# Toeplitz lower halves copied on chip by GpSimd, and carried states multiplied in two 64-row products

### Which function is being tuned?

```python
xn = _layernorm(x, axis=-1)
# a causal convolution of each channel d over its sequence of 4096, by a kernel k[d, t] that is a
# sum of 16 decaying exponentials, plus a residual
q = 1.0 - sigmoid(delta) * sigmoid(alpha)
k = einsum('dnl,dn->dl', sigmoid(delta) * beta * exp(t * log(q)), gamma * scale)
s = irfft(rfft(xn^T, 2l) * rfft(k, 2l))[..., :l]^T + xn * omega
# a mixture of 8 experts, the two best of each row
gate_logits = xf @ Wg.T + bg                       # top 2, softmax
g = silu(sum over the two experts of gate_w * (xf @ We[e].T + be[e]))
return x + s * g
```

### What was edited?

The lower left quarter of a Toeplitz tile equals its upper right quarter. The kernel after reads only the upper half from DRAM; GpSimd copies the quarter to the lower lanes once the transfer has landed (`low_half`), and TensorE waits for that copy (`t_low`) instead of for the transfer. GpSimd is in order: it deals two scatters behind each copy of groups 15 to 46, where it issued them eight at a time before. The states of channels 0 to 3 of a group lie on lanes 0 to 63 and those of channels 4 to 7 on lanes 64 to 127, so the carried states go through two products of 64 rows and 256 columns into two neighbouring banks, and the masked right side that VectorE writes has half the elements. The rest of the diff moves PSUM banks: one bank for the transposed powers, a pair of banks for each group's result.

```diff
+HC = GC // 2
+HP = P // 2
...
-        maskcq = sb("maskcq", [P, NG, GC])
+        maskcq = sb("maskcq", [P, NG, HC])
...
-        bank = [ctx.enter_context(nc.psum_tensor(f"bank{i}", [P, D], f32)) for i in range(8)]
+        bank = [ctx.enter_context(nc.psum_tensor(f"bank{i}", [P, D], f32)) for i in range(4)]
+        ypair = [ctx.enter_context(nc.psum_tensor(f"pair{b}", [P, 2, D], f32)) for b in range(2)]
+        bank += [ypair[b][:, r] for b in range(2) for r in range(2)]
...
         def toeplitz_in(eng, g, b):
 
-            eng.dma_start(TT[b][0:P // 2], kr_top[:, bass.ds(g * GC, GC), :]).then_inc(t_in[b], 16)
-            eng.dma_start(TT[b][P // 2:P, :, 0:P // 2], kr_low[:, bass.ds(g * GC, GC), :]).then_inc(t_in[b], 16)
+            eng.dma_start(TT[b][0:HP], kr_top[:, bass.ds(g * GC, GC), :]).then_inc(t_in[b], 16)
+
+        def landed(eng, g, k, i):
+
+            if isinstance(g, int) and g < LG0 * 4:
+                eng.wait_ge(t_in[g % 3], g // 3 * 16 + 16)
+                return TT[g % 3]
+            eng.wait_ge(t_in[k], i * 16 + (16 * (LG0 * 4 // 3 - LG0 + 1) if k < 3 else 16 * (1 - LG0)))
+            return TT[k]
...
-            for g in range(0, XD, 2):
-                x_copy(g)
-
+            def low_half(g, k, i):
+
+                tile = landed(pool, g, k, i)
+                pool.drain()
+                G_.tensor_copy(tile[HP:P, :, 0:HP], tile[0:HP, :, HP:P]).then_inc(t_low, 1)
+                pool.drain()
+
+            for g in range(XD + 3):
+                if g < XD and g % 2 == 0:
+                    x_copy(g)
+                low_half(g, g % 4, g // 4)
             pool.wait_ge(slot_ready, 1)
-            G_.memset(TT[3][:, :, P // 2:P], 0.0).then_inc(t_zero, 1)
-            for i in range(NT // 8):
-                need(pool, sc_done, i * 128)
-                then_dma(i)
-                for k in range(8):
-                    scatter(i * 8 + k)
+            G_.memset(TT[3][:, :, HP:P], 0.0).then_inc(t_zero, 1)
+            for g in range(XD + 3, NG):
+                low_half(g, g % 4, g // 4)
+                n = (g - XD - 3) * 2
+                if n < NT:
+                    need(pool, sc_done, (n - 8) * 16)
+                    then_dma(n // 2 % 8)
+                    for k in range(2):
+                        scatter(n + k)
             pool.wait_ge(sc_done, 16 * NT)
...
                 V_.tensor_tensor(
-                    rhs2[:, b].rearrange("p d (s t) -> p d s t", s=NB),
+                    rhs2[:, b, 0:HC].rearrange("p d (s t) -> p d s t", s=NB),
                     maskcq[:, bass.ds(g, 1), :].rearrange("p o d -> p (o d)").unsqueeze(2).unsqueeze(3)
-                    .to_broadcast([P, GC, NB, TPB]),
-                    SC[:, b, :, 0:TPB].unsqueeze(1).to_broadcast([P, GC, NB, TPB]), ALU.mult
+                    .to_broadcast([P, HC, NB, TPB]),
+                    SC[:, b, :, 0:TPB].unsqueeze(1).to_broadcast([P, HC, NB, TPB]), ALU.mult
                 ).then_inc(rhs2_ready, 1)
...
-                nc.tensor.transpose(bank[k % 2][:, 0:P], Rg[:, k], ident).then_inc(vt_done, 1)
+                nc.tensor.transpose(bank[0][:, 0:P], Rg[:, k], ident).then_inc(vt_done, 1)
...
             def within(g, k, i):
 
-                if isinstance(g, int) and g < LG0 * 4:
-                    tile = TT[g % 3]
-                    pe.wait_ge(t_in[g % 3], g // 3 * 32 + 32)
-                else:
-                    tile = TT[k]
-                    pe.wait_ge(t_in[k], i * 32 + (96 if k < 3 else -160))
+                tile = TT[g % 3] if isinstance(g, int) and g < LG0 * 4 else TT[k]
+                pe.wait_ge(t_low, g + 1)
                 need(pe, o_ev, g - 1)
                 for c in range(GC):
+                    if isinstance(g, int) and g == 1 and c == HC:
+                        pe.wait_ge(lg_used, 1)
+                    at = c % HC * NT
                     for h in range(P // CT):
-                        last = nc.tensor.matmul(bank[4 + k % 2][CT * h:CT * h + CT, c * NT:(c + 1) * NT],
+                        last = nc.tensor.matmul(bank[4 + k % 2 * 2 + c // HC][CT * h:CT * h + CT, at:at + NT],
                                                 tile[:, c, CT * h:CT * h + CT], Xg[:, k % 2, c],
-                                                start=(c == 0), stop=False)
+                                                start=(c % HC == 0), stop=False)
                 last.then_inc(t_done, 1)
 
             def before(g, k):
 
                 pe.wait_ge(rhs2_ready, g + 1)
-                nc.tensor.matmul(bank[4 + k % 2][:, :], Rg[:, k], rhs2[:, k % 2].rearrange("p d t -> p (d t)"),
-                                 start=False, stop=True).then_inc(s2_done, 1)
+                for r in range(2):
+                    rows = slice(HP * r, HP * r + HP)
+                    last = nc.tensor.matmul(bank[4 + k % 2 * 2 + r][:, 0:HC * NT], Rg[rows, k],
+                                            rhs2[rows, k % 2, 0:HC].rearrange("p d t -> p (d t)"),
+                                            start=False, stop=True)
+                last.then_inc(s2_done, 1)
```

More of the change, by code:

```diff
@@ L37 @@
 EPS = 1e-5
-C_ID, C_TRI, C_MASK, C_DESC, C_PAIR, C_DA, C_DB, C_ONE, C_E0, C_E1, C_IOTA, C_SUM = (
-    0, 128, 256, 264, 272, 300, 328, 356, 357, 358, 359, 360)
-NCST = 392
+C_ID, C_TRI, C_MASK, C_DESC, C_PAIR, C_DA, C_DB, C_ONE, C_E0, C_E1, C_IOTA, C_SUM, C_HALF = (
+    0, 128, 256, 264, 272, 300, 328, 356, 357, 358, 359, 360, 392)
+NCST = 396
 MW = 32
@@ L145, in program @@
         TB = RT[:, 0:NX * TF].rearrange("p (i f) -> p i f", f=TF)
-        bank = [ctx.enter_context(nc.psum_tensor(f"bank{i}", [P, D], f32)) for i in range(8)]
-        pLG = bank[6][:, :].rearrange("p (t e) -> p t e", e=NE)
+        bank = [ctx.enter_context(nc.psum_tensor(f"bank{i}", [P, D], f32)) for i in range(4)]
+        ypair = [ctx.enter_context(nc.psum_tensor(f"pair{b}", [P, 2, D], f32)) for b in range(2)]
+        bank += [ypair[b][:, r] for b in range(2) for r in range(2)]
+        pLG = bank[7][:, :].rearrange("p (t e) -> p t e", e=NE)
         s_par, s_coef = sem("s_par"), sem("s_coef")
@@ L156, in program @@
         kz_out = sem("kz_out")
-        lg_ev, lg_done = sem("lg_ev"), sem("lg_done")
+        lg_ev, lg_done, lg_used = sem("lg_ev"), sem("lg_done"), sem("lg_used")
         w_in, w_free = [sem("w_in0"), sem("w_in1")], sem("w_free")
@@ L181, in program @@
         t_in = [sem(f"t_in{b}") for b in range(4)]
-        t_done, s2_done, o_ev = sem("t_done"), sem("s2_done"), sem("o_ev")
+        t_low, t_done, s2_done, o_ev = sem("t_low"), sem("t_done"), sem("s2_done"), sem("o_ev")
         s_out = [sem(f"s_out{q}") for q in range(NQ)]
@@ L205, in group_of @@
             return XN[:, bass.ds(g // GPQ, 1), :, bass.ds(g % GPQ * GC, GC)].rearrange("p o t d -> p d (o t)")
-        kr_top = bass.AP(kr.tensor, 0, [[1, P // 2], [2 * P, D], [1, P]])
-        kr_low = bass.AP(kr.tensor, P // 2, [[1, P // 2], [2 * P, D], [1, P // 2]])
+        kr_top = bass.AP(kr.tensor, 0, [[1, HP], [2 * P, D], [1, P]])
         def toeplitz_in(eng, g, b):
-            eng.dma_start(TT[b][0:P // 2], kr_top[:, bass.ds(g * GC, GC), :]).then_inc(t_in[b], 16)
-            eng.dma_start(TT[b][P // 2:P, :, 0:P // 2], kr_low[:, bass.ds(g * GC, GC), :]).then_inc(t_in[b], 16)
+            eng.dma_start(TT[b][0:HP], kr_top[:, bass.ds(g * GC, GC), :]).then_inc(t_in[b], 16)
[5 more added lines that the diff above has]
+            return TT[k]
         def need(eng, semaphore, value):
@@ L376, in _ @@
             G_.tensor_tensor(cmask, mask, PW[:, 2].unsqueeze(2).to_broadcast([P, NG, GC]), ALU.mult)
-            G_.tensor_tensor(maskcq[:], mask, PW[:, 3].unsqueeze(2).to_broadcast([P, NG, GC]), ALU.mult)
+            G_.tensor_tensor(maskcq[:], col(C_HALF, HC).unsqueeze(1).to_broadcast([P, NG, HC]),
+                             PW[:, 3].unsqueeze(2).to_broadcast([P, NG, HC]), ALU.mult)
             pool.drain()
@@ L570, in v_out @@
                     nc.scalar.activation(V[:, b, o].rearrange("p (h r) -> p h r", r=2 * NS)[:, :, half],
-                                         bank[b][:, 0:P].rearrange("p (h r) -> p h r", r=2 * NS)[:, :, half],
+                                         bank[0][:, 0:P].rearrange("p (h r) -> p h r", r=2 * NS)[:, :, half],
                                          ACT.Copy).then_inc(v_ev, 1)
@@ L591, in s_back @@
                 act.wait_ge(s2_done, g + 1)
-                nc.scalar.activation(group_of(g).rearrange("p d t -> p t d"),
-                                     bank[4 + b][:, :].rearrange("p (d t) -> p t d", d=GC),
+                nc.scalar.activation(group_of(g).rearrange("p (r d) t -> p t r d", r=2),
+                                     ypair[b][:, :, 0:HC * NT].rearrange("p r (d t) -> p t r d", d=HC),
                                      ACT.Copy).then_inc(o_ev, 1)
@@ L798, in weight_scale @@
                 v.wait_ge(wm_done, 1)
-                V_.tensor_reduce(scl[:, 0:1], bank[7][:, 0:P], AX.X, ALU.max)
```

(29 more changed lines are left out.)

### What did one profiled run look like?

The page is one execution under the profiler, slowest core; times in us unless marked ns, Lnnn a source line. Parts: engine busy times, 40 slices in busy tenths (PEclk is TensorE's granted clock), DMA queues, the critical chain, the costliest instruction groups (busy, mean ns, idle before and its releaser), DMA issues.

```text
span 837.1 us, 26191 instructions
## 1 busy us (share of the span) xinstructions
PE 714.5 (85%) x8490; PEld 393.6 (47%) x8491; DVE 555.3 (66%) x1093; ACT 439.5 (53%) x861; POOL 476.2 (57%) x750
## 2 busy tenths in 40 slices
PE   0576677878898897689999999998999999999893
PEld 0454454545555555334444444444455545554451
DVE  4887758874456666246766666766677777777574
ACT  2456674424356556445555555555555555555452
POOL 5543231145656502247687777776766776766675
PEclk9989999899999999799999999999999999999998
DMA  7887854449979999853332333333333334343320
GB/s 217 252 259 223 229 144 116 94 101 299 218 174 297 293 320 286 271 156 103 113 96 91 96 105 119 120 124 112 102 112 108 109 109 120 124 125 99 117 74 25
DMA packets 168208, 130.89 MB, mean 156 GB/s; under 512 B 47563, under 2 KB 147147, under 8 KB 168032
## 3 DMA queue, kind: packets, MB, share of 16 engines
q1 hardware_dynamic: 80960, 55.21, 22.1%
q0 software_dynamic: 21728, 50.64, 19.9%
q10 hardware_dynamic: 65472, 24.39, 12.9%
HBM read 105.40 MB, written 38.93 MB: 172 GB/s over the span
## 4 chain that ended last, share of the span: by engine, by line
issue 23%; POOL 22%; PE 21%; DMA 8%; DVE 8%; ACT 7%; ACTq 3%; DVEq 3%; SPq 3%; POOLq 1%
POOL XN L457 7%; POOL R L463 6%; PE bank L1248 5%; POOL out L475 4%; PE bank L1193 3%; POOL carrier L410 3%; PE bank L1185 3%; PE bank L1252 3%; DMA XN<-in_x,Q 2%; DMA XN<-in_x 2%; PE bank L1115 2%; PE bank L1126 2%; ACT XN L524 2%; DMA s_rows<-XN 1%; POOL Q L470 1%
## 5 line engine op out<-in xcount | busy, mean ns | idle before, releaser
L1248 PE MATMUL bank<-XN 128*128 x1280 | 332.4, 382 | 0.0
L1252 PE MATMUL bank<-XN 128*128 x640 | 192.0, 382 | 0.0
L1248 PEld LDWEIGHTS bank<-XN 128*128 128x128 f16 x1280 | 126.3, 99 | 135.6 <-issue 4.6
L1052 DVE SCALAR_TENSOR_TENSOR Xg<-bank,RT,Tb 128x512 f32<-128x512 f32 x80 | 60.1, 751 | 90.6 <-PE bank L1252 88.7
L671 ACT ACTIVATE Tb<-XN,RT 128x512 f32 x160 | 106.8, 714 | 24.5 <-issue 20.1
L463 POOL DMA_INDIRECT R<-s_rows,Q x83 | 93.1, 1122 | 46.5 <-issue 25.6
L475 POOL DMA_INDIRECT out<-R,Q x80 | 92.7, 1158 | 42.4 <-issue 42.4
L457 POOL DMA_INDIRECT XN<-in_x,Q x83 | 86.0, 1036 | 51.5 <-issue 51.5
L657 ACT ACTIVATE XN<-XN,RT 128x512 f32<-128x512 f32 x82 | 66.5, 812 | 86.7 <-DMA XN<-in_x,Q 86.4
L664 ACT ACTIVATE XN<-bank 128x512 f16<-128x512 f32 x81 | 48.4, 597 | 98.4 <-PE bank L1239 92.1
L1252 PEld LDWEIGHTS bank<-XN 128*128 128x128 f16 x640 | 63.0, 99 | 76.8 <-issue 2.4
(11 more groups left out here) (160 smaller groups left out, 959.6 us busy)
## 6 DMA issues: line engine op xcount, KB each, us to landing
XN<-in_x SPq DMA_DIRECT2D x64, 256.0 KB, 4.3
s_rows<-XN SPq DMA_DIRECT2D x32, 512.0 KB, 7.8
Tb<-kr ACTq DMA_DIRECT2D x34, 256.0 KB
R<-in_weT SPq DMA_DIRECT2D x16, 512.0 KB, 6.4
Q<-kr ACTq DMA_DIRECT2D x28, 256.0 KB
Tb<-kr ACTq DMA_DIRECT2D x34, 128.0 KB
Rg<-in_weT SPq DMA_DIRECT2D x16, 256.0 KB, 3.2
Q<-in_weT SPq DMA_DIRECT2D x16, 256.0 KB, 3.4
```

What stands on the lines that cost most here:

```text
L1052: V_.scalar_tensor_tensor(out=tt[b], in0=bank[2 + b][:, :], scalar=TB[:, bass.ds(n, 1), 6], in1=ba[b], op0=ALU.mult, op1=ALU.add).then_inc ...
L1248: nc.tensor.matmul(bank[y + b][:, :], xmT[b][:, 0, c * P:(c + 1) * P], W16[:, bass.ds(e, 1), f, c].rearrange("p o h -> p (o h)"), start=(c ...
L1252: last = nc.tensor.matmul(bank[y + b][:, :], xmT[b][:, 1, c * P:(c + 1) * P], W16[:, bass.ds(e, 1), 0, c].rearrange("p o h -> p (o h)"), s ...
```

### What were the times without the change?

| | before |
|---|---|
| time, median of 3 runs | 833.76 us (832.05 to 834.63) |
| the profiled execution's own time | 838.86 us |
| its span | 837.1 us |
| PE busy | 714.5 us (85%) |
| DVE busy | 555.3 us (66%) |
| ACT busy | 439.5 us (53%) |
| POOL busy | 476.2 us (57%) |
| DMA | 130.89 MB, q10 (the Toeplitz reads) 24.39 MB |

### What was predicted before the run?

The prediction took GpSimd to become the limit of groups 15 to 46 at 4.0 us each: +28 us there, -4 us in the first groups, -15 us in the last 18, sum +9 us, giving 843 us, range 824 to 860.

### Faster or slower?

Run time went up by 11.7%.

The kernel after takes 932.79 us, median of 4 runs (932.50 to 932.82), beside 834.01 us before: a ratio of 1.1175, 95% interval 1.1137 to 1.1214, or 98.8 us more. These lines are of the page of the kernel after: its span, its slices of busy tenths for TensorE (PE) and VectorE (DVE), and the granted clock (each of the 40 slices is 23.3 us).

What follows compares the result with a forecast made beforehand.

Steps and rivals of the forecast that it cites:

- the price of the drains: GpSimd, around the added copy of each group: the copy's drains were estimated at 0.15 us per group.
- the period of groups 15 to 46: GpSimd, groups 15 to 46: scatters, carrier operation, copy and drains sum to 4.0 us per group, above 3.1 us before.
- idle for about a seventh of that stretch: GpSimd in the kernel before, groups 15 to 46: idle about a seventh of the time there.
- the limit of groups 15 to 46: Groups 15 to 46: GpSimd, with two scatters and a copy per group, sets the pace at 4.0 us a group.
- the 843 forecast for the whole change: Whole kernel: 843 us predicted, range 824 to 860, a sum of +9 us; slower had a chance of 0.57.
- 28 us lost in groups 15 to 46: Groups 15 to 46: 32 groups at GpSimd's 4.0 us take 128 us for 100 us, +28 us.
- 4 us given back before them: First groups, where VectorE's multiply is on the path: about 4 us saved.
- 15 us behind them: Last 18 groups, DMA queues full and ScalarE issuing two transfers: 3.5 us falls to some 2.7 us, -15 us.
- 0.65 us of TensorE: Carried-state product, each group: half the columns, two instructions of 672 ns, removed, about 0.65 us of TensorE.
- 0.35 us of VectorE: VectorE multiply, each group: about 0.35 us of its 693 ns removed.
- the overlap: TensorE, each group: more than 0.65 us saved if the two 64-row products overlap; no size given.
- the forecast 2.7: Last 18 groups: some 2.7 us per group, down from 3.5 us, with the second Toeplitz transfer gone.

### Why was the prediction wrong?

**The main cause.** The kernel after lost 98.8 us because the copy of the Toeplitz lower half on GpSimd stands between two drains, and for 32 of 64 groups it follows a pair of scatters (indirect DMAs that GpSimd issues). A drain behind an indirect DMA did not end before the DMA had landed: with a drain put behind eight scatters of the kernel before, the next GpSimd instruction began 4.4 to 5.7 us after the last scatter, and without it at once. In the kernel after, 31 copies behind a pair of scatters waited 94.0 us for the drain ahead of them, 3.0 us each, and every one of them began 0.20 us after the last record of its scatters' landing. TensorE waited 91.7 us for the copies, in 31 times. With both drains replaced by waits on the semaphores of GpSimd's own earlier instructions the kernel took 845.28 us, 9.9 us over the kernel before on the same chip (835.40), in place of 98.8 us over it. With only the first replaced it took 901.21 us: the wait moved behind the copy, and still came once per group.

**The step that failed** is the price of the drains. The prediction gave them 0.15 us per group, and had the period of groups 15 to 46 at 4.0 us: two scatters of 1.4 us, 0.35 us for the carrier operation, 0.7 us for the copy, 0.15 us for the drains. The drain ahead of the copy alone cost 3.0 us and the period was 6.4 us. Nothing in the profile of the kernel before priced this: its GpSimd timeline has no drain behind a scatter. But that profile had a row to be wary of: GpSimd's waits for the landing of its scatters, 24.3 us in 7 times, 3.5 us each, once per eight scatters (total us, times, longest).

```profile
POOL carrier L410 <- DMA slot_table<-TOK,SLOT: 24.3, 7, 4.7
```

The prediction had GpSimd idle for about a seventh of that stretch; these waits alone are 24.3 of the 114 us that the scatters took, about a fifth. The change deals the scatters two at a time, and an order of "drain, copy, drain" between them turns that landing wait from 7 into about 32, each on the path of a group. The Trainium skill (GPSIMD Engine Reference, Instruction dispatch) says that consecutive GpSimd instructions are no barrier between its eight cores, and that an instruction which reads partitions that another core wrote needs a wait on the producer's semaphore. No run here shows such a stale read. The copy reads what the tile's transfer wrote, and waits for that transfer already; whether it needs any order to GpSimd's own earlier instructions wasn't tried. The kernel with semaphore waits has such an order at 845.28 us, the one with drains at 932.79.

**What was right, and what was luck.** GpSimd became the limit of groups 15 to 46, as forecast, though TensorE was the busiest engine of the page. Without the drains the kernel took 845.28 us, close to the 843 forecast for the whole change, but that closeness is in part luck, as two errors cancel. The forecast was 28 us lost in groups 15 to 46, 4 us given back before them and 15 us behind them. In the profiled execution of the kernel without the drains the middle groups lost 15.7 us (117.7 for 102.0 us; 3.7 us each for the forecast 4.0, with the copy at 0.61 us for 0.7), the groups before gave back 2.2 us and those behind 6.0 us.

**What was given back** was too high. The prediction took 0.65 us of TensorE and 0.35 us of VectorE off each group, and 15 us off the last 18 groups. The two 64-row products did span 0.70 us where one 128-row product spanned 1.12, so 0.42 us, and the multiply took 0.45 us for 0.69, so 0.24 us. The reason given for the 0.65 us was wrong as well: each product has half the columns, but there are two of them, so as many columns pass as before, and all that was saved is that they overlap. The prediction had named the overlap only as something that might come on top. Yet with the products and the half mask alone, and the lower halves read from DRAM as before, the kernel took 833.29 us, a ratio of 0.9983 (0.9945 to 1.0021). TensorE was busy for 15.3 us less from 183 to 346 us and the groups came no sooner, so TensorE's time did not set their pace. The transfers may have (DMA share 0.95 to 1.09 in these groups), and TensorE waited longer for its other operands (ScalarE's transposed powers 12.3 us for 8.0, VectorE's copies 10.5 us for 8.2); which of them it was, no run isolates. The last groups of the kernel after went at 3.1 us, not the forecast 2.7. There the bytes do account for the time: the DMA engines moved 305 GB/s for 301 before, at a share of 1.10 for 1.07, which is 0.94 MB per group for 1.05 MB. The Toeplitz read of 128 KB is gone from each group, the weight reads and stores are not, and at an unchanged rate 2.7 us would have needed 0.82 MB.

**The clock did not set the pace.** The granted clock was 0.58 in the slow stretch (a mean over its two levels, 1.2 and 2.4 GHz), and the Toeplitz products of a group took 1.93 us where they take 1.10 at full clock. But TensorE sat idle before them until the copy, 91.7 us in 31 times, 3.0 us each, so the lower clock did not set the pace. With the drains gone the clock of 183 to 283 us was 0.88.

**How long a landing takes.** In the kernel before with a drain behind every second batch, the scatters had landed 2.4 us after the start of the last one at 186 us, where the DMA share was 0.46, and 5.7 us after it at 277 us, where it was 1.21. The Trainium skill (DMA: Bandwidth & Descriptors, the anatomy of one DMA on the GpSimd path) puts the fixed cost of such a DMA at about 2.0 us, most of it the receipt of the last write. The trace is near that in the first case and far above it in the second. That the load is the reason isn't shown: no run varied it alone.

**What stays open.** The instruction behind the drain began a fixed time after the last landing, 0.20 us for a pair of scatters and 0.77 or 0.78 us for eight; why these two differ isn't shown. That the last 9.9 us of the loss are GpSimd's own 3.6 to 3.7 us per group is read from the trace (TensorE waited 31.2 us for the copies in that kernel, from 183 to 360 us), and wasn't tried by moving the copy to another engine.

### What carries over to other kernels?

Before work is put on GpSimd between its indirect DMAs, count the drains that would follow one of them: each costs the landing of that DMA, 1.7 to 5.7 us here, not the fraction of a microsecond that it costs behind a computation. Where an order between its own computations is all that is needed, wait on their semaphores. And an engine whose spare time is filled with small pieces for the busiest one becomes part of that engine's loop: what counts is then its whole period per group, fixed waits included, not its busy share.

### What did the runs show of the hardware?

Two GpSimd drains between two copies cost 0.23 us together. One drain behind scatters lasts 4.39 to 5.74 us (eight scatters) or 1.66 to 5.47 us (two, 3.0 us in the mean), and the next instruction begins 0.20 us (two) or 0.77 to 0.78 us (eight) after the last scatter has landed. A GpSimd copy right behind a scatter starts within 0.05 us of its end. Two products of 64 rows and 256 columns in float32 (four instructions of 0.38 to 0.48 us), on the two halves of the lanes and into two banks, overlap and span 0.70 us at full clock, for 1.12 us of one with 128 rows and 512 columns. A GpSimd copy of 512 float32 elements from lanes 0 to 63 to lanes 64 to 127 takes 0.61 us, where a strided one of 512 elements over all lanes takes 1.05 to 1.18 us in the mean.
